# Value matmuls moved ahead of the side piece in every slot of the first attention

**Trace summary.** One profiled execution on the slowest core, in us unless ns is written; L12 is line 12 of the kernel. 1 busy time (PEld: TensorE's weight loads), 2 busy tenths in 40 slices (PEclk: granted clock), 3 DMA queues, 4 the chain that ended last, 5 costly groups with the idle time before them and its releaser, 6 DMA issues. The chain is left out here.

```text
span 1398.1 us, 22687 instructions
## 1 busy us (share of the span) xinstructions
PE 1214.7 (87%) x6739; PEld 621.9 (44%) x6739; DVE 949.8 (68%) x2869; ACT 865.9 (62%) x1716; POOL 511.7 (37%) x788
## 2 busy tenths in 40 slices
PE   3689999995787899999999999999999999987492
PEld 2233333332462344544544544544545545545272
DVE  5457777755014787888888788888888798784110
ACT  1699999993233667567667566666667567661040
POOL 1100333335371333233434433433434434434255
PEclk9999999997897999999999999999999999999697
DMA  5575444369731666576666666676676666568122
GB/s 145 125 237 170 138 133 131 127 215 217 152 35 39 151 148 154 133 167 152 148 167 149 150 159 153 147 162 151 136 163 151 137 159 144 129 159 233 47 24 23
DMA packets 132937, 197.92 MB, mean 142 GB/s; under 512 B 35166, under 2 KB 76077, under 8 KB 132816
## 3 DMA queue, kind: packets, MB, share of 16 engines
q1 hardware_dynamic: 104848, 138.67, 38.8%
q0 software_dynamic: 27392, 56.76, 19.4%
q10 hardware_dynamic: 576, 1.05, 0.2%
HBM read 61.75 MB, written 39.24 MB: 72 GB/s over the span
## 5 line engine op out<-in xcount | busy, mean ns | idle before, releaser
L1745 ACT ACTIVATE tile<-tile,low 128x512 f32<-128x512 f32 x512 | 363.6, 714 | 246.4 <-DVE low L1831 246.2
L1521 POOL DMA_DIRECT2D crossed<-blocks x512 | 253.8, 504 | 488.9 <-DVE blocks L1844 446.7
L1831 DVE CUSTOM_DVE_ANT_0 tile<-s_ps,bias 128x512 f32<-128x512 f32 x512 | 330.8, 682 | 44.1 <-PE s_ps L1608 37.7
L680 ACT ACTIVATE probs_a<-score_ps,gbound 128x1024 f32<-128x1024 f32 x256 | 264.1, 1132 | 36.5 <-PE score_ps L997 32.1
L1608 PE MATMUL s_ps<-kT,qT 64*128 64x512 f32 x1024 | 261.8, 623 | 15.5 <-DVE low L1831 14.0
L1844 DVE STREAM_TRANSPOSE blocks<-tile 128x512 f32<-128x512 f32 x384 | 256.8, 694 | 0.0
L1628 PE MATMUL o_psb<-crossed,v_b 128*64 128x512 f32 x512 | 238.0, 607 | 15.4 <-DMA crossed<-blocks 13.5
L389 POOL DMA_INDIRECT slots<-rows_r,slot_r x128 | 128.0, 1000 | 72.5 <-issue 49.9
L1608 PEld LDWEIGHTS s_ps<-kT,qT 64*128 64x128 f32 x1024 | 85.7, 186 | 135.1 <-issue 92.1
L1010 PE MATMUL o_ps<-probs_a,v_ext 128*32 128x512 f32 x1024 | 136.0, 604 | 3.3 <-DVE o_sb L805 3.3
L1633 PE MATMUL o_psb<-crossed,v_b 128*64 128x256 f32 x512 | 128.4, 393 | 1.1 <-issue 1.1
(11 more groups left out here) (195 smaller groups left out, 1605.0 us busy)
## 6 DMA issues: line engine op xcount, KB each, us to landing
crossed<-blocks SPq DMA_DIRECT2D x512, 96.0 KB
crossed<-blocks POOLq DMA_DIRECT2D x512, 96.0 KB
inv_row<-inv_rows SPq DMA_DIRECT2D x128, 128.0 KB
q_parts<-parts SPq DMA_DIRECT2D x32, 256.0 KB, 3.0
k_stack<-k_parts SPq DMA_DIRECT2D x32, 256.0 KB, 2.6
q_stack<-q_parts SPq DMA_DIRECT2D x32, 256.0 KB, 3.0
w_f<-in_w SPq DMA_DIRECT2D x32, 256.0 KB, 6.2
k_parts<-parts SPq DMA_DIRECT2D x28, 256.0 KB, 3.9
```

What stands on the lines that cost most here:

```text
L680: nc.scalar.activation(probs[q % 2][:, c % 4 // 2, pair:pair + 2, :].rearrange("p h t -> p (h t)"), score_ps[(b * NCH + c) % 3][:, :], ACT ...
L1521: pool.dma_start(strip_to(n, a, m), strip_from(n, a, m)).then_inc(crossed_sw[n % 2], 16)
L1745: nc.scalar.activation(tile[(b * NS + k) % RING][s][:, :], tile[(b * NS + k) % RING][s][:, :], ACT.Exp, bias=low[n % 2][:, s, i:i + 1], sc ...
L1831: nc.vector.tensor_tensor_reduce(out=tile[(b * NS + k) % RING][s][:, :], in0=s_ps[k % 2][s][:, :], in1=bias[:, h, off:off + S], scale=1.0, ...
```

**Old kernel.**

| what | value |
|---|---|
| median of three runs | 1400.16 us (1398.45 to 1401.77) |
| profiled execution, its own time | 1399.79 us |
| its span in the trace | 1398.1 us |
| TensorE matmul busy | 1214.7 us (87%) |
| VectorE busy | 949.8 us (68%) |
| ScalarE busy | 865.9 us (62%) |
| GpSimd busy | 511.7 us (37%) |
| 100 to 200 us (first attention): TensorE, VectorE, ScalarE | 91.32, 70.39, 95.48 us |
| 200 to 300 us (first attention): TensorE, VectorE, ScalarE | 90.06, 70.49, 94.21 us |
| granted TensorE clock, 0 to 300 us | 1.00 of full speed |

**Task.**

```python
q = (x @ Wq.T).reshape(B, S, H, D).transpose(0, 2, 1, 3)   # B=8, S=512, H=16, D=8
k = (x @ Wk.T).reshape(B, S, H, D).transpose(0, 2, 1, 3)
v = (x @ Wv.T).reshape(B, S, H, D).transpose(0, 2, 1, 3)
q = _l2norm(q)
k = _l2norm(k)
scores = g_scale * jnp.einsum('bhqd,bhkd->bhqk', q, k)
attn = jax.nn.softmax(scores, axis=-1)
out = jnp.einsum('bhqk,bhkd->bhqd', attn, v)
...
x = x + _L0_attn_a_ref(_layernorm(x, axis=-1), ...)
x = x + _L0_ffn_ref(_layernorm(x, axis=-1), ...)
x = x + _L0_attn_b_ref(_layernorm(x, axis=-1), ...)
x = x + _L0_ffn_ref(_layernorm(x, axis=-1), ...)
```

**Patch.** In `attend` of the TensorE program the call of `values` moves from behind the side piece to in front of it, in every slot of every batch. No instruction is added or removed, and the programs of the other engines are the same.

```diff
             def attend(b, before, more):
                 for pair in range(NCH // 2):
                     scores(b, pair, before)
+                    if pair >= 2:
+                        values(b, pair // 2 - 1, pair % 2)
+                    elif before:
+                        values(b - 1, 7, pair)
                     if more and pair in MORE:
                         extra_more(b, MORE[pair])
                     if not more and pair in LAST:
                         extra_last(b, LAST[pair])
-                    if pair >= 2:
-                        values(b, pair // 2 - 1, pair % 2)
-                    elif before:
-                        values(b - 1, 7, pair)
```

**After the run.** The kernel now needs 1.3% more time.

| | before | changed |
|---|---|---|
| median of three runs | 1400.16 us (1398.45 to 1401.77) | 1418.54 us (1414.27 to 1421.92) |
| ratio to the kernel before | | 1.0129, 95% interval 1.0081 to 1.0177 |
| span of the profiled execution | 1398.1 us | 1420.2 us |
| start of the last exponential of the first attention | 327.6 us | 356.3 us |
| 100 to 200 us: TensorE, VectorE, ScalarE busy | 91.32, 70.39, 95.48 us | 84.64, 63.83, 86.40 us |

The account below looks back on a forecast made before the run. The prediction took ScalarE's exponentials to bound the first attention, TensorE close behind. Its terms summed to some 19 us, later stages shifting in series; it took 18 and predicted 1418 us, range 1407 to 1427.

Parts of the forecast that it names:

- ScalarE's exponentials bound it, TensorE is close behind: First attention, 60 to 300 us: ScalarE's exponentials are the bound; it waited for scores only 9.2 us in 24 pieces.
- the slack of half a microsecond a slot: First attention: a TensorE stall longer than its slack, half a microsecond a slot, shows in the time.
- Slots 13 and 14, 1.25 us a batch: Group end: o_ps copy waits behind turning piece and side copy, logits piece follows values; next scores 1.25 us later.
- Slots 1 and 2, 0.85 us: Same order with a 1.1 us piece in each slot: 1.2 us lost, 0.85 net of slot 1's hidden wait.
- that deduction: Slots 1 and 2: values in front hide part of slot 1's wait, taking the 1.2 us loss to 0.85 net.
- Slots 7 to 10, 0.75 us: Value and query pieces a microsecond later, normalisation too; slot 8's wait unhidden, group 1's copy behind the key piece's: 0.75 us.
- the way to the other side: Earlier VectorE copies, values filling TensorE's waits for side pieces: end near 1395 us; chance 0.06 of over 0.2% faster.
- Slot 6 is free of this: Slot 6 of each batch was claimed to escape the delay of the other group ends; no loss was reckoned.
- The last batch, 1 us: Last batch of the first attention: a loss of 1 us was reckoned for it in the sum.
- The sum: First attention: 6 x 1.25 + 6 x 0.85 + 7 x 0.75 + 1, some 19 us; 18 taken.

**Why the prediction was right, and which terms of it were not.**

A slot is one pass of the loop in `attend` (16 a batch): scores, value matmuls and at most one side piece. The value matmuls gather in one buffer, `o_ps`, and all side pieces write another, the side buffer `side_ps`; VectorE copies both out. The values of a group of four heads begin in slots 2, 6, 10 and 14 and wait there until VectorE has copied `o_ps` out. Half clock is a granted clock of 0.5 of full speed.

**The measured time and its main cause.** 1418 us was forecast and 1418.54 measured, slower as forecast. The main cause is the one that was named: at the end of a group VectorE empties the side buffer first and `o_ps` second; with the side piece behind the values the side buffer is ready later, and the values of the next group stand still for it. TensorE's wait for that copy grew from 3.3 to 20.3 us between 60 and 300 us, and the four slots that wait for it make 19.6 of the 28.7 us by which the first attention ends later. The cause is shown by an edit of VectorE alone: with the values in front but `o_ps` copied first, the kernel took 1.0040 of the time before (1.0019 to 1.0060) instead of 1.0129, and the lost 1.16, 0.53 and 1.10 us of slots 2, 10 and 14 were gone. With the old order on TensorE and `o_ps` copied first the loss came in mirror image, 1.0132 (1.0090 to 1.0175): now the pieces of slots 2 and 14 waited up to 1.0 us for the side copies, and those slots grew by 1.10 and 1.05 us. The order of the copies has to match the order of what is computed.

The independent groups of `values` share one buffer. By the Trainium skill, "Perfetto Trace Analysis", section "Matmuls", independent groups should rotate through different PSUM banks, so that the copy-out of one runs under the next. The trace shows what waiting for the copy out of a single buffer cost, 20.3 us; no run here has a second buffer for `o_ps`, so the gain by one is not shown.

**"ScalarE's exponentials bound it, TensorE is close behind."** It held: TensorE's delays came out in ScalarE's wait for scores, which grew from 9.2 to 30.7 us. But the slack of half a microsecond a slot that went with it had no row behind it and wasn't there: in slot 6 TensorE waited 0.42 us and the slot grew by 0.48.

**Slots 13 and 14, 1.25 us a batch** (side copy, then the copy of `o_ps`, then the values with the logits piece behind them). 1.10 measured. The times named for it, values 0.37 us later and a piece of 1.0 us behind them, add up to 1.4 and not to 1.25.

**Slots 1 and 2, 0.85 us** (the same order of work, less what values in front hide of slot 1's wait). 1.16 measured, with 1.2 reckoned before that deduction. The deduction was wrong: slot 1 kept its length to 0.02 us. The wait of the piece in slot 1 (L958) for its input, which it counted on, stands only once in TensorE's waits of 60 to 300 us, 0.5 us, and that is in the batch from which the rows were read.

**Slots 7 to 10, 0.75 us** (the value and query pieces come later, and the copy of `o_ps` lies behind that of the key piece). 0.53 measured, all of it in slot 10, where the values waited 1.03 us for a copy that stood behind the key piece's:

```profile
224.72 0.69 DVE L779 CAST parts<-side_ps 128x512 fp32r<-128x512 f32 x1 [0.24 <-PE side_ps L980]
...
225.33 0.68 DVE L805 COPY o_sb<-o_ps 128x512 f32<-128x512 f32 x1
...
226.16 1.06 PE L1010 MATMUL o_ps<-probs_a,v_ext 128*32 128x512 f32 x8 [1.03 <-DVE o_sb L805]
```

That the waits of slots 8 and 9 would not be hidden after all was right for the changed kernel, slots 8 and 9 are unchanged to 0.01 us; the reason given, the later value piece, is borne out too. With `o_ps` copied first and the value piece of slot 6 in front of the values again, slots 8 and 9 became 0.49 and 0.42 us shorter and the kernel took 0.9973 (0.9947 to 0.9999) of the time before. That is the way to the other side that the prediction had named: values in front do fill TensorE's waits for side pieces, as soon as nothing else is made late by them.

**"Slot 6 is free of this."** This step failed. No side copy stands ahead of `o_ps` there, but the values now ask for it one piece sooner, and the copy alone, 0.69 us, is longer than the scores in front of it: 0.42 us of waiting, 0.48 us a batch. With values in front and `o_ps` copied first it was the one slot still longer.

**The last batch, 1 us.** 5.6 us measured, and this term failed as well. Its slots 9 to 11 and 14 grew by 2.4, 1.2, 1.4 and 0.6 us. In this batch VectorE normalises rows of the batch before (L214) only when GpSimd reports that rows sent out earlier have landed (L395). This is VectorE before, and then changed:

```profile
310.48 1.12 DVE L214 TENSOR_SCALAR rows_r<-x_res,ln_moments_r,ln_r_r 128x128 f32<-128x128 f32 x4 [4.39 <-POOLq L395]
```

```profile
336.43 1.12 DVE L214 TENSOR_SCALAR rows_r<-x_res,ln_moments_r,ln_r_r 128x128 f32<-128x128 f32 x4 [6.61 <-POOLq L395]
```

That is 15.9 us after the first exponential of this batch in the kernel before, and 18.8 us after it in the changed kernel. The side buffer is read out behind it (L812), and for that the turning piece waits. The matmuls of TensorE there, in the changed kernel:

```profile
338.19 1.05 PE L325 MATMUL side_ps<-ident,rows_r 128*128 128x128 f32 x4 [1.77 <-DVE o_norm L812]
...
340.71 1.93 PE L1010 MATMUL o_ps<-probs_a,v_ext 128*32 128x512 f32 x8 [0.74 <-DVE o_sb L805]
342.58 1.88 PE L333 MATMUL side_ps<-w_router_r,xT_r 128*128 128x8 f32 x8
```

The turning piece waits 1.77 us for VectorE and the values then 0.74 us for `o_ps`. The same value matmuls take 1.93 us and not 1.07, the logits piece 1.88 and not 1.06. They run at half clock, as two stretches of this trace show (a line has the stretch and its length, the busy time and count of TensorE's matmuls and weight loads, of VectorE, ScalarE and GpSimd, then the granted clock, the DMA share and GB/s):

```profile
338.00:348.30 10.30, 9.37 (x44) 4.47 (x44) 2.29 (x7) 4.36 (x5) 4.46 (x6) 0.51 0.99 313
157.00:161.00 4.00, 4.00 (x24) 1.42 (x28) 1.97 (x9) 2.24 (x3) 2.77 (x3) 0.57 0.85 311
```

Half clock makes TensorE's matmuls in this batch some 4.2 us longer (an estimate: summed over the pieces, two runs of scores at 0.80 us for 0.51, two of values at 1.93 for 1.07, the logits piece at 1.88 for 1.06, and so on), and most of the 5.6 us goes with it. With values in front and `o_ps` copied first the kernel had no half clock in this batch and added 0.0 us; a kernel that differs from that one only in slot 6 of the other batches had 10.2 us of it and added 4.8. Ahead of the turning piece TensorE stood still 1.7 to 2.7 us in the five traces with half clock in this batch, and at most 1.2 us in the three without. So the step that failed is that this batch would lose by the order alone; why the rows land later, and differently in kernels that are alike here, stays open.

**Half clock, not foreseen.** The kernel before had a granted clock of 1.00 up to 332.7 us. In the profiled changed kernel it fell to 0.5, which is 1.2 of 2.4 GHz, three times within the first attention: from 58.3 and from 157.3 us for 3.4 us, and from 338.2 us for 10.2 us. The last fall came right behind the 1.77 us in which TensorE had nothing to do. Slot 6 of the first batch was 0.96 us longer than in the other batches, and slot 15 of batch 2 by 1.4 us than before; that makes 2.4 us, beside the some 4.2 us in the last batch. The forecast had no term for it. "TensorE: Matmul & The Clock Gate" in the Trainium skill, Part 1, says that the clock has two states, and which of them is granted goes by how busy TensorE has lately been; the two levels are what this trace shows.

**The sum.** 19 us were reckoned for the first attention and 28.7 came: 19.6 in six batches at 3.27 us each, 3.0 in the first, 5.6 in the last, 1.4 in slot 15 of batch 2 by half clock, less 1.1 in slot 15 of four others, and small change. The 3.0 us of the first batch were not there in a second trace of the same kernel (0.3). Of the 28.7 us 6.6 were not in the span of that execution (22.1 us). Its stages behind the first attention had 104.4 us of half clock and those of the kernel before 111.7. Where full clock is double half clock, 7.3 us less of it give back at most 3.7 us, so that 3 us or more stay unexplained. All seven other traces were 4 to 11 us shorter than that of the kernel before behind the first attention, so the one trace of before may have been long there; this wasn't tested. In a second comparison, on another chip, the changed kernel took 1.0202 (1.0144 to 1.0260) of the time before, some 28 us more, near what the first attention lost in its two traces (28.7 and 26.4 us). So that the size of the forecast, 18 us, was met so closely is luck: its sum was 10 us too small for the first attention, by slot 6, the first and the last batch and half clock; the later stages took 6.6 us back, and the profiled execution was the longest of three, 3.7 us over the rise of the median.

**What to carry to other kernels.**

Where one engine fills two buffers in turn and another empties them in a fixed order, moving a producer is only half an edit: the order of the copies has to be moved with it. Here moving the producer alone cost 1.3%, moving the copies alone cost 1.3%, and moving both cost 0.4%. Before moving work in front of a wait, ask of every buffer that it writes when that was last emptied and what stands ahead of the emptying; then look at what the moved work used to hide, as in slot 6. And read such a change slot by slot: with the old order in slots 2, 6, 10 and 14 alone the kernel took 1.0065 of the time before, and only the slot lengths showed the 0.9 us a batch that it gained in slots 8 and 9.

**What the runs showed of the hardware.**

Each kernel has one trace here, the changed kernel two. The kernel before, and the kernel with the copies exchanged, had no half clock in the first attention; the other six traces had 13.6 to 23.9 us of it. A stretch of 3.4 us cost the stage about 1.0 to 1.6 us. Two traces of the changed kernel agree in part on where it falls: both have a stretch of 3.4 us in slot 15 of batch 2 (at 157.3 and 154.9 us) and one of 10.2 us in the last batch, and only one has a stretch at 58.3 us. Fewer waits were no safeguard: the kernel with `o_ps` copied first and the old order in slot 6, which had the shortest waits for copies of all, had five falls in its profiled execution.
